# A semaphore wait left out of one engine's instructions in a transformer layer on eight cores

### What does this kernel compute?

```python
xn = layernorm(x)                          # x: 1 x 8192 x 2048
# attention, 16 heads of 128, 4 key/value heads
q, k, v = xn @ Wq.T + bq, xn @ Wk.T + bk, xn @ Wv.T + bv
sq, sk = elu(q) + 1, elu(k) + 1
kv   = einsum('bhsd,bhse->bhde', sk, v)    # sum over all 8192 tokens
norm = einsum('bhsd,bhd->bhs', sq, sk.sum(axis=2))
attn = einsum('bhsd,bhde->bhse', sq, kv) / (norm[..., None] + 1e-6)
att_out = attn @ Wo.T
# feed-forward, hidden 8192
xq, sx = quantize_rowwise(xn);  w1q, s1 = quantize_global(W1)
h  = gelu((xq @ w1q.T) * (sx * s1 / 127**2) + B1)
hq, sh = quantize_rowwise(h);   w2q, s2 = quantize_global(W2)
return x + att_out + (hq @ w2q.T) * (sh * s2 / 127**2) + B2
```

### What does the change do?

In `op`, instructions of TensorE ("te") no longer wait for their own engine's semaphore. They still raise it, and all other waits and all other engines stay as they were.

```diff
     def op(q, fn, waits=()):
         sk = QSEM[q]
-        w = list(waits) + [(sk, C[sk])]
+        w = list(waits) + ([] if q == "te" else [(sk, C[sk])])
         C[sk] += 1
         w = tuple((k, v) for k, v in w if v)
```

### Where does the old version spend its time?

How to read it: one execution, slowest core, us unless ns; L and a number is a source line. 1 busy time by engine, 2 the same in 40 slices (tenths; PEclk the granted TensorE clock), 3 DMA queues, 4 the chain that set the end, 5 groups by cost and what they waited for, 6 DMA issues and landing times.

```text
span 9978.5 us, 43295 instructions; the slowest of 8 cores (9910.1 to 9978.5 us)
## 1 busy us (share of the span) xinstructions
PE 4600.9 (46%) x8020; PEld 828.7 (8%) x8020; DVE 1804.3 (18%) x2228; ACT 900.1 (9%) x935; POOL 1128.5 (11%) x959
## 2 busy tenths in 40 slices
PE   1343434342515161323557655555555074747474
PEld 0000000000101010000001111010101010101010
DVE  1212121212120202222220111111111302020202
ACT  1000000000000000101110011111111111010101
POOL 0101010101010110011220000000000112121202
DMA  3020211111120203001111000000010011111111
GB/s 108 31 70 34 65 38 62 42 55 49 38 65 24 80 10 100 28 22 44 32 36 58 35 34 30 34 30 34 34 41 35 21 52 52 55 52 54 52 54 53
DMA packets 151673, 459.17 MB, mean 46 GB/s; under 512 B 19472, under 2 KB 19600, under 8 KB 130960
## 3 DMA queue, kind: packets, MB, share of 16 engines
q1 hardware_dynamic: 141120, 428.00, 13.3%
q0 software_dynamic: 10320, 28.41, 1.0%
HBM read 438.42 MB, written 17.90 MB: 46 GB/s over the span
## 4 chain that ended last, share of the span: by engine, by line
PE 41%; DMA 16%; issue 14%; DVE 13%; POOL 8%; ACT 6%; SPq 1%; DVEq 1%; POOLq 0%; ACTq 0%
PE pp L532 12%; PE pp L656 11%; DMA pww<-w 7%; DMA xf<-xT 6%; PE pp L297 5%; PE pp L291 5%; PE pp L417 3%; PE pp L483 3%; DVE amc L187 3%; POOL pb L282 2%; DVE ft L279 1%; POOL xi L514 1%; ACT pwb L515 1%; ACT pb L206 1%; DVE rows L446 1%
## 5 line engine op out<-in xcount | busy, mean ns | idle before, releaser
L532 PE MATMUL pp<-pb,pwb 128*128 128x512 bf16 x2048 | 1196.2, 584 | 955.2 <-ACT pwb L515 658.9
L656 PE MATMUL pp<-pb,pwb 128*128 128x512 bf16 x2048 | 1196.2, 584 | 950.0 <-ACT pwb L625 497.3
L291 PE MATMUL pp<-pb 128*128 128x512 bf16 x1024 | 598.2, 584 | 1818.0 <-POOL pb L282 1380.2
L297 PE MATMUL pp<-pb 128*128 128x512 bf16 x1024 | 598.2, 584 | 152.9
L417 PE MATMUL pp<-pb,pwb 128*128 128x512 bf16 x512 | 299.0, 584 | 407.7 <-ACT pwb L409 333.7
L187 DVE TENSOR_REDUCE amc<-pww 128x1 f32<-128x2048 f32 x128 | 292.6, 2286 | 758.1 <-DMA pww<-w 758.1
L532 PEld LDWEIGHTS pp<-pb,pwb 128*128 128x128 bf16 x2048 | 214.9, 105 | 1936.5 <-issue 1936.5
L656 PEld LDWEIGHTS pp<-pb,pwb 128*128 128x128 bf16 x2048 | 214.9, 105 | 1931.1 <-issue 1931.1
L537 DVE TENSOR_TENSOR ft<-pp,smb 128x512 f32<-128x512 f32 x128 | 88.5, 692 | 1517.2 <-PE pp L532 1517.2
L483 PE MATMUL pp<-pb,pwb 128*128 128x512 bf16 x512 | 299.0, 584 | 96.8 <-ACT pwb L476 20.5
L302 DVE TENSOR_TENSOR ft<-pp,bkvb 128x512 f32<-128x512 f32 x64 | 44.3, 692 | 1555.2 <-PE pp L297 1555.1
(11 more groups left out here) (132 smaller groups left out, 3029.9 us busy)
## 6 DMA issues: line engine op xcount, KB each, us to landing
pww<-w SPq DMA_DIRECT2D x128, 1024.0 KB, 4.9
pww<-w SPq DMA_DIRECT2D x512, 256.0 KB, 3.6
xf<-xT SPq DMA_DIRECT2D x176, 512.0 KB, 3.5
pb<-d_x SPq DMA_DIRECT2D x80, 256.0 KB, 2.6
pww<-wq SPq DMA_DIRECT2D x16, 1024.0 KB, 7.6
pww<-wo SPq DMA_DIRECT2D x16, 1024.0 KB, 5.1
y<-ft POOLq DMA_DIRECT2D x32, 256.0 KB, 2.3
d_x<-pb POOLq DMA_DIRECT2D x20, 256.0 KB, 2.3
```

The costliest lines, as they stand in the source:

```text
L291: op("te", lambda e, ki=ki, tt=tt, xs=xsrc: e.matmul(pp[2][:, :], xs[ki][:, 128 * tt:128 * (tt + 1)], WKB[ki // 2][:, (ki % 2) * 512:(ki % ...
L297: op("te", lambda e, ki=ki, tt=tt, xs=xsrc: e.matmul(pp[3][:, :], xs[ki][:, 128 * tt:128 * (tt + 1)], WVB[ki // 2][:, (ki % 2) * 512:(ki % ...
L532: op("te", lambda e, ki=ki, p=p, h0=h0, b=b: e.matmul(pp[b][:, :], pwb[p][:, 128 * ki:128 * (ki + 1)], X1Q[ki][:, h0:h0 + 512], start=(ki ...
L656: e.matmul(pp[2 * r + cg][:, :], pwb[p][:, kl * 512 + 128 * r:kl * 512 + 128 * r + 128], rhs_t[:, h0:h0 + 512], start=(ki == 0), stop=(ki ...
```

### What were the times without the change?

| what | value |
|---|---|
| time, median of 2 runs | 9947.99 us (9936.91 to 9959.07) |
| profiled execution, its own time | 9980.11 us |
| its span, slowest core (core 4) | 9978.5 us |
| TensorE matmul busy | 4600.9 us, 46% of the span |
| VectorE, ScalarE, GpSimd busy | 1804.3, 900.1, 1128.5 us |
| DMA | 459.17 MB, mean 46 GB/s |
| matmuls of 512 columns in keys/values (L291, L297) | 1024 + 1024, in 64 token blocks of 32 |
| in queries (L417), output projection (L483) | 512, 512, each in 16 steps of 32 |
| in W1 (L532), W2 (L656) | 2048, 2048, each in 64 steps of 32 |
| W1 stage, W2 stage in the span | about 5590 to 7737 us, about 7900 to 9978 us |
| chain that ended last, by engine | PE 41%, DMA 16%, issue 14%, DVE 13%, POOL 8%, ACT 6% |

### What did the forecast say?

TensorE's wait for itself bounds the runs, weight preparation then bounds W2; gains of 1810 (runs), 510 and 100 (W2), 210 (output projection) and 55 us (short matmuls) sum to 2690 us, so about 7250 us, range 6950 to 7750.

### Faster or slower?

The kernel now needs 28.8% less time.

The changed kernel takes 7079.4 us (median, 7058.49 to 7125.94) against 9961.4 us before (9936.91 to 9976.61). The ratio is 0.7115, 95% interval 0.7094 to 0.7136: 2882 us less.

What follows compares the result with a forecast made beforehand.

Steps and rivals of the forecast that it cites:

- The wait as the limit inside a run: Inside runs of 32 matmuls TensorE waits only for itself; starts 733 ns apart, without the wait 422 or 211 ns.
- 0.825 ns per column: Cost per matmul column: 383 more columns cost 316 ns, taken as the 1.2 GHz level.
- the 0.15 us between matmuls: Strongest way to no gain: TensorE's own turnaround from weight load to matmul, period stays 733 ns, 9950 us; within 2% 0.03.
- half of each run of 32 matmuls goes at either clock level: W1, queries, most keys/values: a run takes 10.1 us instead of 23.5, gaining 13.3 us times 136, 1810 us.
- the 13 us a step of the output projection: Output projection: gains about 13 us in each of 16 steps, 210 us.
- the short matmuls: Short matmuls: gain some 55 us in all.
- A clock that stays at 1.2 GHz, the rival at 7820 us: 136 runs gain 1350 us, W2 and projection steps stay at 13.5 us, time about 7820 us; chance 0.2.
- W2 bound by the preparation of weights: W2: load 6.25 us plus scaling and casting 5.5 us, 11.8 us a step instead of 23.5; 510 us over 44 steps.
- the other 20: W2 steps other than the 44 with resident operands: gain perhaps 100 us.
- The waits between runs: W1: the chain between runs stays, with 9.98 us of waiting in 33.29 us from one step to the next.

### Why was the prediction right?

Predicted were 7250 us, 6950 to 7750, by leaving out a wait that made each TensorE instruction wait for the completion of the one before; measured were 7079.4 us against 9961.4 us.

**The main cause.** The wait cost 0.306 us per matmul, in nearly all large products on the path that sets the end: a matmul of 512 columns took 733 ns from start to start with it and 427 ns without it at the same clock level. That part alone is 9.8 us per run of 32. Without the wait the run is dense, and after its first part the granted clock is 1.00 and a matmul takes 216 ns, which brings the run in W1 to 591.9 us / 64 = 9.25 us on average, another 4.4 us. In W1, 64 x (9.8 + 4.4) = 909 us against 906.5 us measured. Further runs bear this out. With the wait put back only in W1, for the second 16 matmuls of each run, these took 0.525 us each at a granted clock of 1.00, so the wait costs 0.31 us at the high level as well. With the wait left out in W1 alone, W1 fell to 1238.2 us and the kernel to 9117.6 us, while W2, still waited, stayed at 733 ns and a granted clock of 0.50 for 1974 us. And with every instruction waiting for the one before the previous one, the kernel took 7348 us, with 43294 instructions against 43295 before and 35276 in the changed kernel: it is the predecessor's completion that cost, not the presence of a wait, nor the 8019 instructions more.

The Trainium skill, "TensorE: Matmul & The Clock Gate", Part 2, "Step-by-step: what each phase is for", says that the drain of one matmul overlaps the fill of the next when they are issued back to back. The trace agrees in kind: 427 ns from start to start without the wait, 733 ns with it. How much of the 306 ns is the drain, and how much the semaphore and the next weight load, no run separates.

**The wait as the limit inside a run, and 0.825 ns per column (from matmuls of 512 and 129 columns) as the 1.2 GHz level: right.** The profile of before granted 1.00, against the column time. The prediction went by the column time; with the wait left out in W1 alone, the waited W2 behind it has the same 733 ns under 0.50. The forecast 422 and 211 ns per matmul were measured as 427 and 216 ns.

**That the 0.15 us between matmuls is TensorE's own turnaround and not the wait, so that nothing is gained: it fell.** Starts now lie 427 ns apart at the same clock level, less than the 584 ns that one matmul was listed with.

**That half of each run of 32 matmuls goes at either clock level, so that a run takes 10.1 us: right in kind, mis-sized.** With the 13 us a step of the output projection it made about 150 of the nearly 200 us by which the forecast of 2690 us fell short. In W1, 10.6 of 32 matmuls on average ran at the low level, not 16, and the stage gained 906.5 us instead of 851 us. In the keys/values four short matmuls precede each run, and 7.5 of the long ones on average were at the low level; the 56 runs that don't wait for their operands shortened by 14.1 us each instead of 13.3 us, 47 us more in all. The rest of that stage's surplus, 920 us instead of 800 us, came from terms beside the runs: the short matmuls gained 1.3 us a block instead of 0.9 us, and the stretches between tiles and behind the runs, put at nothing, some 45 us. The output projection leaves TensorE little idle time; most of its steps took 6.9 us at a granted clock of 1.00, 7.5 us on average, and it gained 256 us instead of 210 us. That the queries gained just the 213 us forecast is luck: their runs shortened by 14.2 us and not 13.3 us, but TensorE's other time in each step grew by 1 us.

**A clock that stays at 1.2 GHz, the rival at 7820 us: it fell** with the granted clock of 1.00 in the second part of the runs. The Trainium skill, same page, Part 1, says sustained activity releases a half-rate clock; the trace agrees, 0.51 in the first part of a run and 1.00 in the second. What the runs pay for starting low was measured by giving TensorE work in most of its idle time in W1: its runs fell from 9.25 to 7.8 us on average and the kernel to 6978.7 us, although 24 of the 64 runs then went at a granted clock of 0.81.

**W2 bound by the preparation of weights, 11.8 us a step: right.** A step with resident operands took 11.6 us on average instead of 23.5 us. In three steps read from the trace TensorE waited 1.3 to 4.4 us for the cast of the weights, and a run of 7.07 us and one of 8.75 us both fitted into steps of 11.3 to 11.5 us, so there the rise of the clock is no longer worth its full size. The 44 such steps gained 501 us against 510 us forecast, the other 20 some 95 us against 100 us, though no reason had been given for the 100 us.

**The waits between runs: unchanged, as predicted.** A W1 run still follows 10.0 us of waiting, now longer than the run itself.

### What carries over to other kernels?

TensorE, made to wait for its own last instruction, paid 0.31 us per matmul here at either clock level; waits on the own engine are worth finding even where every single one looks harmless, and waiting two instructions back kept most of the gain (7348 us, against 7079 us without the wait and 9961 us with it). Size such a change in two terms, latency hidden and clock level reached, and then look for the stage in which another engine ends the wait. Check the granted clock against the time per column, and against the starts of single matmuls, before believing it.

### What was not expected of the hardware?

A profile may show a granted clock of 1.00 that is no reading: with the wait left out in W1 alone, the same 733 ns per matmul stood under 1.00 before W1, the only dense stage, and under 0.50 after it.

The wait cost the same at both clock levels, 306 ns (733 against 427) and 309 ns (525 against 216).

In single stretches of dense work the granted clock was 0.81, a third value. Here is a window of the changed kernel in the keys/values, 24 matmuls in 5.95 us:

```profile
2081.05:2087.00 5.95, 5.95 (x24) 2.53 (x23) 0.00 (x0) 0.00 (x0) 0.00 (x0) 0.81 0.00 0
```

A matmul then takes about 262 ns from start to start, evenly through the window. The Trainium skill, "TensorE: Matmul & The Clock Gate", Part 1, names a current limit at 13/16 of the clock when three cores of a die run dense matmuls; the number agrees, and no run here varied how many cores are busy.

A window's granted clock is a mean, and 0.81 is not always that third value. A run in W2 shows it as well:

```profile
5781.00:5789.80 8.80, 8.75 (x32) 3.48 (x32) 1.51 (x2) 1.05 (x1) 1.04 (x1) 0.81 0.35 117
...
5781.74 0.15 PEld L656 LDWEIGHTS pp<-pb,pwb 128*128 128x128 bf16 x1 [0.28 <-issue]
5782.17 0.15 PEld L656 LDWEIGHTS pp<-pb,pwb 128*128 128x128 bf16 x1 [0.28 <-issue]
...
5784.67 4.63 PEld L656 LDWEIGHTS pp<-pb,pwb 128*128 128x128 bf16 x22 [0.21 <-issue]
```

There the weight loads lie 0.43 us apart at first and then 22 of them fill 4.63 us, 0.21 us each: the run began at the 1.2 GHz level and ended at the 2.4 GHz one, with starts 427 ns and then 216 ns apart.
